# A layer of spectral attention and a mixture of experts on eight cores: first weight loads two tiles ahead, weights in 0.5 MB pieces, projections by columns, spectra of K and V in turn, scatter behind gate and up

### Which function is being tuned?

```python
h = layernorm(x); q, k, v = h @ Wq.T, h @ Wk.T, h @ Wv.T
mem = cumsum(fft(k) * fft(v), axis=position)
x = x + ifft(mem * conj(fft(q))).real
h = layernorm(x)
shared = silu(h @ sw_gate) * (h @ sw_up) @ sw_down
gate = softmax(h @ gate_w); top 2 of 8 experts, weights normalised
routed = sum over the two experts e of w[e] * (silu(h @ ew_gate[e]) * (h @ ew_up[e])) @ ew_down[e]
x = x + shared + routed
```

### What was edited?

A group's first indirect loads are issued before the group ahead of it is done (gate/up after its seventh tile, down after its eighth), with semaphores of their own. SyncE's loads are cut into eight pieces (gate and up) and four (down) of 0.5 MB, each released by another half tile of the group ahead. The projections' weights come in pieces of 256 columns and all 1024 rows instead of pieces of 256 rows and all columns, so that a piece is enough for two blocks of output; the statistics of the first chunk's tiles are taken between the last four pieces. The spectra come in the order K, V (first halves), K, V (second halves), Q. The scatter of a chunk waits until TensorE has done gate and up of it. The first tile of down takes its matmuls in an order in which both of those that need the last gated block come last.

```diff
--- before.py
+++ after.py
...
@@ -264,6 +266,13 @@
     s_v = sem("s_v")
     s_p = sem("s_p")
 
+    def piece(a):
+        return a.rearrange("p (k d) -> p k d", d=256)
+
+    def columns(a, j):
+
+        return a.rearrange("p (k d) -> p k d", d=D)[:, :, j * 256:(j + 1) * 256]
+
     def xt(i):
         s = i % 12
         return XR[:, s * D:(s + 1) * D]
@@ -274,6 +283,9 @@
 
     def sw_at(w, k, a, b):
         return SW[:, w * 8192 + k * 1024 + a:w * 8192 + k * 1024 + b]
+
+
+    BLOCK = (0, 1, 4, 5, 2, 3, 6, 7, 8, 9, 10, 11)
 
 
     def tensor(pe):
@@ -287,8 +299,8 @@
                         pe.wait_ge(act_m, i - 1)
                     for half, src in ((0, CE), (1, CO)):
                         for k in range(4):
-                            if dm == 0:
-                                pe.wait_ge(dve_wf if half == 0 else pool_wf, w * 4 + k + 1)
+                            if dm % 2 == 0 and k == 0:
+                                pe.wait_ge(dve_wf if half == 0 else pool_wf, w * 4 + dm // 2 + 1)
                             t = pe.matmul(PAIR[i % 2][:, half * 512:(half + 1) * 512],
                                           wf[:, half * 4096 + k * 1024 + dm * 128:
                                              half * 4096 + k * 1024 + (dm + 1) * 128],
@@ -333,9 +345,9 @@
                     pe.wait_ge(dve_inv, (c - 1) * 4 + 3 + p)
                     pe.wait_ge(act_inv, (c - 1) * 4 + 3 + p)
                 for half in range(2):
-                    s = (p % 4) * 2 + half
+                    s = (BLOCK[p] % 4) * 2 + half
                     for k in range(8):
-                        t = pe.matmul(PAIR[p % 2][:, half * 512:(half + 1) * 512], m_at(p // 4, k, s),
+                        t = pe.matmul(PAIR[p % 2][:, half * 512:(half + 1) * 512], m_at(BLOCK[p] // 4, k, s),
                                       XLNT1[:, k * TC:(k + 1) * TC], start=(k == 0), stop=(k == 7))
                 t.then_inc(pe_sp, 1)
                 if c and 3 <= p <= 6:
@@ -409,13 +421,16 @@
                                   XLNT2[:, k * TC:(k + 1) * TC], start=(k == 0), stop=(k == 7))
                 t.then_inc(pe_h if which == 0 else pe_gu, 1)
 
+        ALL = [(dh, kf) for dh in range(2) for kf in range(8)]
+        FIRST = [(dh, kf) for dh in range(2) for kf in range(7)] + [(0, 7), (1, 7)]
+
         def down(c, tl):
             if tl >= 2:
                 pe.wait_ge(dve_acc, c * 4 + tl - 1)
             else:
                 pe.wait_ge(dve_hu, c * 8 + 7 + tl)
-            for dh in range(2):
-                for kf in range(8):
+
+            for dh, kf in (FIRST if tl == 0 else ALL):
                     if tl == 0 and dh == 0 and kf == 7:
                         pe.wait_ge(dve_hu, c * 8 + 8)
                     t = pe.matmul(PAIR[tl % 2][:, dh * 512:(dh + 1) * 512],
@@ -479,7 +494,11 @@
                 pe.wait_ge(q_ost, q)
             else:
                 pe.wait_ge(dve_pos, 8)
-            pe.wait_ge(d_ldn, 16 * (q + 1))
+            j, i = q // NG, q % NG
+            if i:
+                pe.wait_ge(d_ldn, 16 * (q - j))
+            else:
+                pe.wait_ge(d_fdn[j % 2], 16 * (j // 2 + 1))
             for dh in range(2):
                 for k in range(8):
                     t = pe.matmul(PC[:, dh * 512:(dh + 1) * 512], HGT[q % 2][:, k * 128:(k + 1) * 128],
@@ -550,12 +573,13 @@
                 if p == 0 and c:
 
                     act.wait_ge(dve_g, c * 2)
-                if p == 4 and c:
+                if p == 2 and c:
                     act.wait_ge(pe_inv, c * 4)
                 if p == 8 and c:
                     act.wait_ge(pool_inv, c * 4)
                 act.wait_ge(pe_sp, c * 12 + p + 1)
-                act.copy(out=BIG[:, p * 1024:(p + 1) * 1024], in_=PAIR[p % 2][:, :]).then_inc(act_sp, 1)
+                b = BLOCK[p]
+                act.copy(out=BIG[:, b * 1024:(b + 1) * 1024], in_=PAIR[p % 2][:, :]).then_inc(act_sp, 1)
                 if c and 3 <= p <= 6:
                     t2(c - 1, p - 3)
                 if p == 7:
@@ -718,7 +742,7 @@
             kr, ki = KB[:, o:o + 1024], KB[:, o + 1024:o + 2048]
             vr, vi = VB[:, o:o + 1024], VB[:, o + 1024:o + 2048]
             ta, tb, tc, td = (TB[:, i * 1024:(i + 1) * 1024] for i in range(4))
-            v.wait_ge(act_sp, c * 12 + 6 + 2 * par)
+            v.wait_ge(act_sp, c * 12 + 4 + 4 * par)
             if par:
                 v.wait_ge(act_sum, c * 8 + 4)
             else:
@@ -983,11 +1007,13 @@
                 v.wait_ge(pe_m, 8)
             wf = BIG[:, (w % 2) * 8192:(w % 2 + 1) * 8192]
             st = WST[:, (j % 6) * 2048:(j % 6 + 1) * 2048]
-            event(v.tensor_tensor(wf[:, k * 1024:(k + 1) * 1024], st[:, 0:1024], st[:, 1024:2048], OP.add),
-                  dve_wf, j + 1)
+            event(v.tensor_tensor(columns(wf[:, 0:4096], k), piece(st[:, 0:1024]), piece(st[:, 1024:2048]),
+                                  OP.add), dve_wf, j + 1)
+            if j >= 8:
+                v.wait_ge(d_x[j - 8], 16)
+                stats(0, j - 8, j - 8)
         v.wait_ge(d_cr, 64)
         own(v.tensor_copy(OFF[:, 0:8], FC[:, 8:16]))
-        stats1(0)
         v.wait_ge(pe_m, 16)
         norms1(0, 0, 4)
         stats1(1)
@@ -1177,12 +1203,13 @@
                 p.wait_ge(pe_m, 8)
             wf = BIG[:, (w % 2) * 8192:(w % 2 + 1) * 8192]
             st = WST[:, (j % 6) * 2048:(j % 6 + 1) * 2048]
-            event(p.tensor_tensor(wf[:, 4096 + k * 1024:4096 + (k + 1) * 1024], st[:, 0:1024],
-                                  st[:, 1024:2048], OP.subtract), pool_wf, j + 1)
+            event(p.tensor_tensor(columns(wf[:, 4096:8192], k), piece(st[:, 0:1024]),
+                                  piece(st[:, 1024:2048]), OP.subtract), pool_wf, j + 1)
         own(p.memset(XLN2[:, 0:ROW], 0.0))
         p.wait_ge(d_cr, 64)
         after()
         event(p.tensor_copy(XLN2[:, 1024:1026].bitcast(I32), IDS[:, 32:33]), pool_one, 1)
+        rstd(0, 0)
         p.wait_ge(dve_wf, 12)
         p.wait_ge(pool_wf, 12)
         for r in range(3):
@@ -1205,8 +1231,12 @@
             softmax(c)
             if c == 6:
                 inv(7)
+            elif c < 6:
+
+                p.wait_ge(pe_gu, 8 * c + 8)
+            scatter(c)
+            if c == 6:
                 rstd(1, 7)
-            scatter(c)
             if c < 6:
                 for j in range(4 * c + 2, 4 * c + 4):
                     cast(j // 3, j % 3)
@@ -1227,13 +1257,13 @@
             j = q // NG
             at = j % 2 * SLOT
             if part == 0:
+                dst, src, landed = RING[:, at:at + 16384], wgu_d, d_lgu if q % NG else d_fgu[j % 2]
                 if q % NG == 0:
-                    p.wait_ge(d_rgu[j % 2], 16 * (j // 2 + 1 + j % 2))
-                dst, src, landed = RING[:, at:at + 16384], wgu_d, d_lgu
+                    p.wait_ge(d_rgu[j % 2], (16, 32)[j % 2] + 128 * (j // 2))
             else:
+                dst, src, landed = RING[:, at + 16384:at + SLOT], wdn_d, d_ldn if q % NG else d_fdn[j % 2]
                 if q % NG == 0:
-                    p.wait_ge(d_rdn[j % 2], 16 * (j // 2 + 1))
-                dst, src, landed = RING[:, at + 16384:at + SLOT], wdn_d, d_ldn
+                    p.wait_ge(d_rdn[j % 2], 16 + 64 * (j // 2))
             p.indirect_dma_start(out=dst, out_offset=None, in_=src[:, :],
                                  in_offset=bass.IndirectOffsetOnAxis(ap=EVT[:, q:q + 1], axis=0),
                                  bounds_check=last, oob_is_err=False).then_inc(landed, 16)
@@ -1260,19 +1290,26 @@
         load(0, 0)
         load(1, 0)
         for q in range(NQ):
+            j, i = q // NG, q % NG
             p.wait_ge(q_gu, 2 * (q + 1))
-            if q + 1 < NQ:
+            if i < NG - 1:
                 load(0, q + 1)
             if q + 4 < NQ:
                 gather(q + 4)
             if q:
                 p.wait_ge(q_dn, q)
+            if i:
                 load(1, q)
             if q == 1:
                 for t in range(12):
                     p.wait_ge(d_y[t], 48 if t < 8 else 32)
             if q:
                 add_rows(q - 1)
+
+            if i == 6 and j < NE - 1:
+                load(0, q + 3)
+            if i == 7 and j < NE - 1:
+                load(1, q + 2)
         add_rows(NQ - 1)
         p.wait_ge(d_sc, 16 * NQ)
 
@@ -1286,8 +1323,8 @@
             if j >= 6:
                 sp.wait_ge(dve_wf, j - 5)
                 sp.wait_ge(pool_wf, j - 5)
-            sp.dma_start(out=WST[:, (j % 6) * 2048:(j % 6 + 1) * 2048].rearrange("p (a d) -> p a d", d=D),
-                         in_=w_dr[w][:, :].rearrange("(a k p) d -> k p a d", a=2, p=128)[k]
+            sp.dma_start(out=WST[:, (j % 6) * 2048:(j % 6 + 1) * 2048].rearrange("p (r d) -> p r d", d=256),
+                         in_=w_dr[w][:, :].rearrange("(r p) (j d) -> j p r d", p=128, d=256)[k]
                          ).then_inc(d_wst[j % 6], 16)
 
         def expert_in(e, at, src, s):
```

(26 more changed lines are left out.)

### What does the profiler show before the change?

How to read it: one execution, slowest core, us unless ns; L and a number is a source line. 1 busy time by engine, 2 the same in 40 slices (tenths; PEclk the granted TensorE clock), 3 DMA queues, 4 the chain that set the end, 5 groups by cost and what they waited for, 6 DMA issues and landing times.

```text
span 1826.8 us, 25153 instructions; the slowest of 8 cores (1791.7 to 1826.8 us)
## 1 busy us (share of the span) xinstructions
PE 1654.7 (91%) x8912; PEld 792.9 (43%) x8912; DVE 724.9 (40%) x1403; ACT 513.4 (28%) x697; POOL 617.2 (34%) x506
## 2 busy tenths in 40 slices
PE   4979999999999999997899697997979979889997
PEld 1434444444444444543344343443434434444443
DVE  2567666575757576574422121221211212112221
ACT  2534242332424241421022122221222222222222
POOL 6403333224141323233334243342433424434432
PEclk9989999999999999998999898998999989999998
DMA  9946499999998999834434546446464464544443
GB/s 291 252 78 69 85 171 126 175 123 183 113 170 130 151 158 132 113 139 185 148 73 76 173 70 156 101 68 192 68 158 103 70 181 77 146 107 71 72 66 52
DMA packets 87400, 231.60 MB, mean 127 GB/s; under 512 B 27568, under 2 KB 27696, under 8 KB 84976
## 3 DMA queue, kind: packets, MB, share of 16 engines
q0 software_dynamic: 71344, 131.21, 47.8%
q1 hardware_dynamic: 15936, 98.80, 16.8%
HBM read 667.30 MB, written 122.55 MB: 432 GB/s over the span
## 4 chain that ended last, share of the span: by engine, by line
PE 83%; DMA 9%; issue 3%; DVE 2%; POOL 1%; ACT 1%; another core or an unknown queue 0%; SPq 0%; DVEq 0%; POOLq 0%; ACTq 0%
PE PA L500 13%; PE PB L500 12%; PE PC L485 12%; PE PA L338 9%; PE PB L338 9%; PE PA L407 6%; PE PB L407 5%; DMA RING<-wgu,EVT 5%; PE PA L421 3%; PE PB L421 3%; DMA RING<-wdn,EVT 3%; PE PA L361 2%; PE PB L361 2%; PE TR L472 1%; PE TR L513 1%
## 5 line engine op out<-in xcount | busy, mean ns | idle before, releaser
L500 PE MATMUL PA<-RING,BIG 128*128 128x512 bf16 x1152 | 275.8, 395 | 66.8 <-DMA RING<-wgu,EVT 64.9
L485 PE MATMUL PC<-RING,XLNT 128*128 128x512 bf16 x1152 | 263.7, 383 | 13.5 <-DMA RING<-wdn,EVT 13.5
L500 PE MATMUL PB<-RING,BIG 128*128 128x512 bf16 x1152 | 260.4, 379 | 0.0
L1100 DVE TENSOR_TENSOR XLNT<-SSB,PA 128x512 bf16<-128x512 bf16 x72 | 49.5, 688 | 523.1 <-ACT SSB L628 523.1
L1237 POOL DMA_INDIRECT RING<-wgu,EVT x72 | 74.3, 1031 | 403.9 <-PE PB L500 214.6
L500 PEld LDWEIGHTS PA<-RING,BIG 128*128 128x128 bf16 x1152 | 113.2, 101 | 198.7 <-issue 88.5
L338 PE MATMUL PA<-XLNT,RING 128*128 128x512 bf16 x768 | 173.6, 379 | 1.4 <-ACT XLNT L529 1.4
L338 PE MATMUL PB<-XLNT,RING 128*128 128x512 bf16 x768 | 173.6, 379 | 0.0
L500 PEld LDWEIGHTS PB<-RING,BIG 128*128 128x128 bf16 x1152 | 112.8, 98 | 135.9
L485 PEld LDWEIGHTS PC<-RING,XLNT 128*128 128x128 bf16 x1152 | 110.4, 99 | 136.2 <-issue 19.0
L1100 DVE TENSOR_TENSOR XLNT<-SSB,PB 128x512 bf16<-128x512 bf16 x72 | 49.5, 688 | 200.0 <-ACT SSB L628 200.0
(11 more groups left out here) (169 smaller groups left out, 2058.3 us busy)
## 6 DMA issues: line engine op xcount, KB each, us to landing
RING<-wgu SPq DMA_DIRECT2D x7, 4096.0 KB, 14.8
RING<-x SPq DMA_DIRECT2D x32, 512.0 KB, 17.0
wgu<-ewg POOLq DMA_DIRECT2D x8, 2048.0 KB, 24.5
wgu<-ewu POOLq DMA_DIRECT2D x8, 2048.0 KB, 36.6
wdn<-ewd POOLq DMA_DIRECT2D x8, 2048.0 KB, 34.1
y<-RING SPq DMA_DIRECT2D x32, 512.0 KB, 13.0
RING<-wdn SPq DMA_DIRECT2D x8, 2048.0 KB
RING<-wk SPq DMA_DIRECT2D x4, 1024.0 KB, 16.4
```

Of the source, the lines that this page charges most:

```text
L485: t = pe.matmul(PC[:, dh * 512:(dh + 1) * 512], HGT[q % 2][:, k * 128:(k + 1) * 128], slot(q, DOWN + k * 1024 + dh * 512), start=(k == 0), ...
L500: t = pe.matmul(PAIR[h][:, which * 512:(which + 1) * 512], XGT[q % 2][:, k * 128:(k + 1) * 128], slot(q, (GATE, UP)[which] + k * 1024 + h ...
L1100: v.tensor_tensor(HG[q % 2][:, h * 512:(h + 1) * 512], SG[h], PAIR[h][:, 512:1024], OP.mult).then_inc(q_hu, 1)
```

### How fast was the old version?

| | us |
|---|---|
| time, median of 3 runs | 1838.4 (1835.97 to 1838.85) |
| profiled execution, time | 1828.48 |
| its span, slowest core (7) | 1826.8 |
| fastest core's span (3) | 1791.7 |
| TensorE busy | 1654.7 (91%) |
| VectorE / ScalarE / GpSimd busy | 724.9 / 513.4 / 617.2 |
| mean granted clock of TensorE, core 7 | 0.958 |
| end of the 24 output blocks of the projections | 71.9 |
| last group's issue of a 4 MB load (6 in the expert stage) | 1587.0 |

### Did it help?

The kernel now needs 2.4% less time.

The changed kernel takes 1794.78 us (median), where the kernel before took 1838.01 us beside it: ratio 0.9761, 95% interval 0.9745 to 0.9777. It is faster by 43 us, where 88 us were forecast, and outside the range of 1732 to 1786 us. The profiled executions, from which the rows come, took 1828.48 us before and 1793.71 us after.

A forecast was written before the change was run, and what follows sets the result against it. TensorE's own work was taken to set the time almost everywhere, so only its waiting could go: 85 - 15 + 7 + 1 + 10 = 88 us gained, to 1750 us, range 1732 to 1786 us.

The forecast's parts named there:

- the scatter held behind gate and up: Chunk stage: the scatter moved behind gate and up only shifts work in GpSimd's idle time, about 0 us.
- the 0.5 MB pieces of the weight loads: Expert stage: six pieces per group each delay an empty load, 0.4 us lost in each of 36 cases, 15 us.
- mechanism of the expert stage: Group boundaries: TensorE waits for empty indirect loads behind a 4 MB load; removing this at six boundaries gains 85 us.
- The rival: Expert stage: pieces hold GpSimd's transfers past their slack, it loses over 90 us again, kernel 1845 us; slower 0.03.
- The start: Projections: column pieces feed two output blocks each, GpSimd's 3.32 us per piece sets the pace; 7 us gained.
- The gain in down: Down: seven more matmuls (1.5 us) ahead of the wait for the last gated block, seven or eight times, 10 us.
- the new order of the spectra: Spectra: first products come earlier, but the second wait for ScalarE's sums; 0 to 3 us gained, 1 in the sum.

### Why was the prediction wrong in size: right in direction, half of the gain missing?

It forecast 88 us and 43 us were measured. Two steps account for nearly all of the missing 45 us, with about 20 us each: the scatter held behind gate and up, which was forecast at 0, and the 0.5 MB pieces of the weight loads, which cost 36 us and not 15.

**The mechanism of the expert stage was right.** The prediction said that TensorE waits there for indirect loads that move nothing, because they stand behind 4 MB of weights for a later group. From the stage's first matmul to its last tile the median core took 888.9 us before and 838.6 us after; the last group, with no big load beside it, has 11.25 us a tile in both kernels. With the loads cut into pieces but nothing issued earlier the stage took 836.2 us, with the earlier issue but whole 4 MB loads 837.2 us: each part suffices, and they don't add up. The Trainium skill, "DMA: Bandwidth & Descriptors", section "Queues, rings and completion order", says that a semaphore's increment lands only after every earlier write from that DMA engine, across its queues. The traces agree: an empty load of GpSimd's queue lands in 2.1 us alone, in 4.2 to 4.6 us where 0.5 MB of SyncE's queue stand beside it, and the chain of the kernel before shows 13.3 us behind 4 MB.

**The cost of the pieces was forecast too small.** The prediction took 3.4 us of slack for an empty load and 1.7 us for a piece, and estimated 0.4 us lost in each of 36 cases, 15 us. The slack was right. The price of a piece wasn't: it was taken as its share of a 4 MB load's time, but an empty load beside a piece landed 4.2 to 4.6 us after its issue, not 2.1 us, so a piece delays it by 2.1 to 2.5 us, and 4.2 to 4.6 us is about 1 us over the slack. With the pause around it each of five tiles a group took 12.3 to 12.8 us (fourth group, core 2) instead of 11.25, about 6 us a group and 36 us in all. 85 us less 36 us is the 49 us that the stage gained. Whole loads would not have saved them: with those, the last tile's down load waited instead, and a group took 105.3 to 107.1 us. The rival, over 2 us and a drop of the clock at each of nine tiles, didn't come: no such wait was longer than 1.8 us on core 2, and in the chain the 16 matmuls behind it took 3.61 us, not 6.

**The step that failed is the scatter behind gate and up, forecast at "about 0".** The prediction took GpSimd's idle share for free time and didn't follow its order. Held until gate and up are done, eight scatter issues (10 to 11 us) and two casts of expert weights, the second of which waits 8 to 18 us before it can be issued, stand ahead of the additions to x that free ScalarE's buffers; ScalarE then releases PSUM late, and TensorE starts the next spectra late. TensorE's wait for ScalarE there rose from 5.6 to 30.0 us a core, its wait for VectorE's gated blocks in gate and up from 8.6 to 14.8 us, and the expert stage began at 915.6 us, not at 896.2 us. With the hold alone taken out of the changed kernel, on another chip, the wait for ScalarE was 8.0 us and the expert stage began at 885.5 us; two kernels on that chip that keep the hold, and differ from the change in the expert stage alone, had 19.8 and 20.9 us, and 899.5 and 900.6 us. Without the hold the kernel took 0.966 of the kernel before (two executions, 1759.61 and 1767.57 us against 1826.02 us), and with the hold out and the two casts held in its place 0.9642 (0.9619 to 0.9665), where the whole change has 0.976 (0.9745 to 0.9777). With the hold alone added to the kernel before, that kernel became 1.13% slower (0.68 to 1.59%), 21 us. All this puts the hold at 14 us on the start of the expert stage and at about 20 us of the whole; where the other 6 us lie isn't shown.

How the cost divides between scatter and casts is only partly settled. With the scatter free, the hold put on the casts alone cost nothing (first expert matmul at 886.6 us, against 885.5 us with both free), so late casts alone aren't the cause. The casts ahead of the held scatter took the wait for ScalarE to 0 but brought 50.9 us of waits for the late rows, so the cost of the held scatter without the casts behind it stays open. What is shown is that the scatter and the casts one after the other behind gate and up are costly.

**The start gave 0 to 2 us, not 7.** Column pieces were to let TensorE work on two blocks of output per piece. The blocks' end moved from 69.9 to 69.4 us on the median core; on the chip of the experiments it was 69.6 us with the old pieces and 67.5 us with the new ones. TensorE did begin sooner, but the last weight's pieces, now with a tile of x between them, came 5 us apart (VectorE took them up at 48.15, 53.41, 58.13 and 63.31 us, core 2). So their arrival set the pace, and not the 3.32 us that GpSimd needs for a piece. In the first 60 us core 2 moved 275 GB/s instead of 308, at the same share of 0.96.

**The gain in down was read from one core.** The 10 us for seven more matmuls ahead of the wait for the last gated block, seven or eight times, came from the slowest core, which waited there 24.8 us before; core 6 waited 14 us and the other six 0.9 to 3.1 us. After the change no core waited there over 1.7 us. Core 7 did gain: its expert stage began at 893.4 instead of 905.6 us, in spite of the scatter. But core 2, which had 1.0 us to gain there, is now the slowest.

**One gain wasn't forecast.** In the seventh chunk the scatter no longer stands behind the inverse roots of the last norm. VectorE may not write that norm's rows before the scatter has landed; on core 2 it waited 13.86 us for that before and 2.91 us after. TensorE's second transposes, which need the rows, waited 12.8 us before and 3.6 us after, a core. Every kernel here with that order has 3.5 to 3.7 us, except the one with the casts ahead of the scatter, and the two with the old order 12.3 and 12.8 us, but it wasn't tried by itself. Nor was the new order of the spectra, forecast at 1 us.

### What carries over to other kernels?

A wait moved to an engine that is idle two thirds of the time (GpSimd here) is not free: list what that engine does behind it, in order, with how long its DMAs wait to be issued, down to what releases the engine that sets the time. A transfer that moves no bytes still has a place in line; what helps is fewer bytes ahead of it or an earlier issue, and here one of the two was enough. Price the small waits that are left by the landing time beside a piece against the slack, not by the piece's share of a big load's time. And a wait seen on the slowest core should be looked up on the others, since the core that ends last can change.

### What did the runs show of the hardware?

- An indirect DMA whose indices are all out of bounds costs 1.03 us of GpSimd and lands 2.1 us after its issue; beside a 0.5 MB load of SyncE it took 4.2 to 4.6 us (medians of six groups, core 2), behind 4 MB 13.3 us.
- With casts under way (4 MB read, 2 MB written each), GpSimd can be kept from issuing its next DMA: from the third chunk on the second of a chunk's four casts waited 45 to 57 us and the fourth 8 to 18 us, on cores 2 and 3 after, and once a scatter's seventh part waited 12.67 us. The engine shows as idle meanwhile, with "issue" as the reason. On cores 0 to 2 each of these waits ended 0.31 to 0.54 us after an earlier transfer of the same queue had landed, so it is read as a full queue; how much the queue holds wasn't measured.
- Loads with rows of 1 KB (14335 packets under 2 KB in the first 80 us, 2051 before) moved 11% less per us than with 4 KB at the same busy share (275 and 308 GB/s). The Trainium skill, "DMA: Bandwidth & Descriptors", section "Specifications", sets the least size for line rate at 512 B, by which both row sizes would move as fast. The measurement differs from that, with eight cores loading at once, but the order of the loads was changed too, and the row size wasn't tried alone.
